# Windowed attention: one set of four probability transpositions a group, and scores on 64-row tiles

**Trace summary.** One profiled execution on the slowest core, in us unless ns is written; L12 is line 12 of the kernel. 1 busy time (PEld: TensorE's weight loads), 2 busy tenths in 40 slices (PEclk: granted clock), 3 DMA queues, 4 the chain that ended last, 5 costly groups with the idle time before them and its releaser, 6 DMA issues. The chain is left out here.

```text
span 3659.1 us, 127418 instructions
## 1 busy us (share of the span) xinstructions
PE 3488.3 (95%) x51726; PEld 2482.9 (68%) x51726; DVE 3380.6 (92%) x5653; ACT 2975.8 (81%) x5323; POOL 2576.1 (70%) x3343
## 2 busy tenths in 40 slices
PE   0799999999999999999999999999799999999999
PEld 0588888888888878788888888888444444444444
DVE  9799999999999999999999999999699888888887
ACT  0799999999999989899999999998577777777774
POOL 1677777777777777677777777777555666665654
PEclk9999999999999999999999999999899999999999
DMA  9344444444434433333333333333333433443332
GB/s 396 109 136 124 115 132 133 119 121 133 131 118 123 127 87 101 84 104 104 97 90 104 104 94 94 104 101 83 119 140 145 155 155 146 154 155 144 154 155 84
DMA packets 497157, 464.06 MB, mean 127 GB/s; under 512 B 10176, under 2 KB 469824, under 8 KB 478144
## 3 DMA queue, kind: packets, MB, share of 16 engines
q1 hardware_dynamic: 496576, 455.92, 39.2%
HBM read 321.40 MB, written 134.48 MB: 125 GB/s over the span
## 5 line engine op out<-in xcount | busy, mean ns | idle before, releaser
L1080 POOL TENSOR_TENSOR sb_tf<-sb_cf 128x1024 f32<-128x1024 f32 x256 | 610.1, 2384 | 415.8 <-DVE sb_tl L1061 386.4
L527 PE MATMUL ps_t<-sb_ident,sb_d 128*108 128x128 f32 x4096 | 662.6, 284 | 8.2 <-ACT sb_pt L752 7.1
L574 PEld LDWEIGHTS ps_s<-sb_kf,sb_qb 128*64 128x64 f32 x16384 | 519.2, 138 | 170.4 <-issue 166.2
L703 DVE TENSOR_TENSOR sb_qb<-ps_q,sb_own_head 128x1024 f32<-128x1024 f32 x512 | 621.0, 1213 | 10.5 <-PE ps_q L509 10.4
L835 POOL TENSOR_TENSOR sb_erel<-sb_brel 128x288 f32<-128x288 f32 x512 | 351.2, 686 | 381.4 <-DVE sb_brel L645 379.7
L966 PE MATMUL ps_c<-sb_th,sb_wc_h 128*128 128x512 f16 x1536 | 586.7, 382 | 23.9 <-DVE sb_tl L1061 23.8
L574 PE MATMUL ps_s<-sb_kf,sb_qb 128*64 128x54 f32 x16384 | 585.8, 225 | 1.6 <-DVE sb_scores L676 1.6
L966 PE MATMUL ps_c<-sb_tl,sb_wc_h 128*128 128x512 f16 x1536 | 585.5, 381 | 0.0
L966 PE MATMUL ps_c<-sb_th,sb_wc_l 128*128 128x512 f16 x1536 | 585.3, 381 | 0.0
L865 POOL TENSOR_TENSOR sb_zl<-sb_zf,sb_zh 128x396 f16<-128x396 f32 x512 | 480.8, 939 | 78.1 <-ACT sb_zh L818 78.0
L851 POOL TENSOR_TENSOR sb_prod<-sb_rel,sb_shift 128x192 f32<-128x192 f32 x1024 | 502.5, 512 | 0.0
(11 more groups left out here) (136 smaller groups left out, 8282.4 us busy)
## 6 DMA issues: line engine op xcount, KB each, us to landing
sb_xb<-rows SPq DMA_DIRECT2D x128, 780.0 KB, 7.3
sb_xc<-x SPq DMA_DIRECT2D x64, 1280.0 KB, 5.3
sb_x<-rows SPq DMA_DIRECT2D x128, 512.0 KB, 4.0
x<-sb_x SPq DMA_DIRECT2D x128, 512.0 KB, 3.8
out<-sb_oc SPq DMA_DIRECT2D x64, 1024.0 KB, 3.9
sb_abuf<-rows SPq DMA_DIRECT2D x16, 2048.0 KB, 11.7
sb_st<-rows SPq DMA_DIRECT2D x64, 512.0 KB, 5.1
sb_raw<-wconv SPq DMA_DIRECT2D x1, 576.0 KB, 3.8
```

The source lines that it names most:

```text
L527: last = pe.transpose(ps_t[0:KV, wj * 128:(wj + 1) * 128], d[:, at:at + KV], ident[:])
L574: last = pe.matmul(s_at, qb[:, qc:qc + QB], kf[:, kc:kc + KR], start=True, stop=True)
L703: dve.tensor_tensor(view(qb, 0, 128, vh * QBW + p * NW * QB, [[QB, NW], [QN, HEADS], [1, QN]]), view(ps_q, 0, 128, 0, [[QN, NW], [0, HEADS ...
L1080: pool.tensor_tensor(tf[:, k * TF:(k + 1) * TF], view(cf, 0, 128, c0 + ra * W, [[2 * W, PAIRROWS], [1, W]]), view(cf, 0, 128, c0 + rb * W, ...
```

**Starting point.**

| | before |
|---|---|
| median of the runs | 3661.32 us |
| profiled execution, span | 3659.1 us |
| PE busy | 3488.3 us (95%), 51726 instructions |
| DVE busy | 3380.6 us (92%) |
| ACT busy | 2975.8 us (81%) |
| POOL busy | 2576.1 us (70%) |
| L527 transpositions | 4096, 284 ns each |
| L574 scores | 16384 records, 225 ns each |
| L588 values | 3 x 2048 records, 219 ns each |
| L703 query layout | 512, 1213 ns each |
| L752 and L770 copies to `pt` | 512 each, 583 and 586 ns |
| granted TensorE clock | 0.9 or more of full speed in all but one of 40 slices (0.8) |

**Computes.**

```python
# layer 0; x is (2, 128, 256, 256), float32; windows of 8x8 queries, 12x12 keys, 4 heads of 32
x = x + attention(_gn(x))
# layer 1: 3x3 convolution on the tiles of 32x32 with any value above 1e-6
x = x + conv3x3(_gn(x) * tile_mask) + bias

# attention
qkv = jnp.einsum('bchw,oc->bohw', x, W_qkv)
q, k, v = jnp.split(qkv, 3, axis=1)
...
q = q * SCALE
attn = jnp.einsum('bnd,bmd->bnm', q, k)
attn = attn + rel_pos_emb(q, rel_height, rel_width) + FIXED_MASK
attn = jax.nn.softmax(attn, axis=-1)
out = jnp.einsum('bnm,bmd->bnd', attn, v)
...
return jnp.einsum('bchw,oc->bohw', out, W_out)
```

**Change tried.** The transpositions of a group become four of 128 columns by 128, instead of eight of 108 by 128: each has two slots of 64 columns, for two windows. The lower 64 partitions of `pt` then hold keys of the group's first two windows, the upper ones those of the last two; the other halves of the operand are zeros written once at the start. ScalarE copies 64 and 60 partitions of 512 columns. The values are computed in two parts of 64 and 60 keys (12 before, 24 after), and the output sums over 124 rows. The queries are laid out in two blocks (head parity), not four, and each score matmul becomes two, one for the 64 rows of heads 0 and 1, one for those of heads 2 and 3, with 32 columns each.

```diff
--- before.py
+++ after.py
@@ -40,12 +40,19 @@
 PJ = (UW + 2 * PAD) // 2
 PLANE = PJ * KS
 QP = QS * UW // 2
-KV = KS * (GW * QS + 2)
 WK = KS * QS
 PAIRS = 2 * GW
-DSLOT = KV + WK
+
+
+HK = 64
+HSTEP = 2 * WK
+HKS = (HK, KS * (GW * QS + 2) - HSTEP)
+KV = HK + HKS[1]
+SLABS = PAIRS // 2
+DLO = SLABS // 2 * 2 * HK + WK
 QB = C // 2
-QBW = QB * PAR * NW
+QW = 2 * QN
+QBW = QW * PAR * NW
 
 
 CROWS = 8
@@ -92,7 +99,7 @@
         ident = sb("ident", 128, F32)
         gsum = sb("gsum", 128, F32)
         shift = sb("shift", 2 * QS, F32)
-        own_head = sb("own_head", HEADS, F32)
+        own_head = sb("own_head", 2, F32)
         edge = sb("edge", 2 * STRIPS, F32)
         amax = sb("amax", 3, F32)
         amax_all = sb("amax_all", 3, F32)
@@ -262,7 +269,7 @@
         KU = PAR * NW * KR
         kf = sb("kf", 2 * KU, F32, early)
         qb = sb("qb", 2 * QBW, F32, early)
-        DB = PAIRS * DSLOT
+        DB = SLABS * 2 * HK
         d = sb("d", 2 * DB, F32, early)
         xb = sb("xb", 2 * ZR * LC, F32, early)
         first_loaded = [ctx.enter_context(nc.semaphore(f"b_x_loaded{h}")) for h in range(2)]
@@ -515,16 +522,14 @@
                                          start=(c == 0), stop=(c == 2))
                     last.then_inc(sem["k_mm"], 1)
 
-                def transposes(m, par, py):
-
-                    if py == 0:
-                        pe.wait_ge(sem["norm_done"], m + 1)
-                        need(pe, sem["pt1_done"], m)
-                    else:
-                        pe.wait_ge(sem["pt0_done"], m + 1)
-                    for wj in range(GW):
-                        at = par * DB + (py * GW + wj) * DSLOT - WK * wj
-                        last = pe.transpose(ps_t[0:KV, wj * 128:(wj + 1) * 128], d[:, at:at + KV], ident[:])
+                def transposes(m, par):
+
+                    pe.wait_ge(sem["norm_done"], m + 1)
+                    need(pe, sem["pt0_done"], m)
+                    need(pe, sem["pt1_done"], m)
+                    for slab in range(SLABS):
+                        at = par * DB + slab * 2 * HK
+                        last = pe.transpose(ps_t[:, slab * 128:(slab + 1) * 128], d[:, at:at + 2 * HK], ident[:])
                     last.then_inc(sem["t_mm"], 1)
 
                 def spare_ps_y(u, g, n):
@@ -568,13 +573,16 @@
                                 py, wj = divmod(pr, GW)
                                 for px in range(2):
                                     p, w = 2 * py + px, GW * g + wj
-                                    s_at = ps_s[g % 2][px * QB:(px + 1) * QB, pr * KR:(pr + 1) * KR]
-                                    qc = ub * QBW + (p * NW + w) * QB
+                                    qc = ub * QBW + (p * NW + w) * QW
                                     kc = ub * KU + (p * NW + w) * KR
-                                    last = pe.matmul(s_at, qb[:, qc:qc + QB], kf[:, kc:kc + KR], start=True, stop=True)
+                                    for hp in range(2):
+                                        own = slice(hp * 2 * DH, (hp + 1) * 2 * DH)
+                                        at = px * QB + hp * QW
+                                        last = pe.matmul(ps_s[g % 2][at:at + QW, pr * KR:(pr + 1) * KR],
+                                                         qb[own, qc:qc + QW], kf[own, kc:kc + KR], start=True, stop=True)
                             last.then_inc(sem["s_mm"], 1)
                         if on(n - 3, GT):
-                            transposes(n - 3, (g - 3) % 2, 0)
+                            transposes(n - 3, (g - 3) % 2)
                         ahead = 1 if g < 3 else 2
                         if on(u + ahead, UNITS):
                             project(n, (g + 1) % PAR, slot + ahead, u + ahead)
@@ -585,9 +593,10 @@
                             need(pe, sem["vf_done"], m)
                             for p in range(PAR):
                                 for c, (z, w) in enumerate(PRODUCTS):
-                                    last = pe.matmul(ps_v[0:KV, p * C:(p + 1) * C],
-                                                     z_at(z, vslot, p, GW * WK * vg, [[1, KV]]),
-                                                     w[:, 2 * C:3 * C], start=(c == 0), stop=(c == 2))
+                                    for hi, keys in enumerate(HKS):
+                                        last = pe.matmul(ps_v[hi * HK:hi * HK + keys, p * C:(p + 1) * C],
+                                                         z_at(z, vslot, p, GW * WK * vg + hi * HSTEP, [[1, keys]]),
+                                                         w[:, 2 * C:3 * C], start=(c == 0), stop=(c == 2))
                             last.then_inc(sem["v_mm"], 1)
                         spare_ps_y(u, g, n)
                         if on(n - 4, GT):
@@ -601,12 +610,10 @@
                                 for hd in range(HEADS):
                                     o_at = ps_o[DH * hd:DH * hd + DH, p * 64:(p + 1) * 64]
                                     v_at = vf[0:KV, par * 512 + p * C + DH * hd:par * 512 + p * C + DH * hd + DH]
-                                    p_at = view(pt, 0, KV, par * 1024 + py * 512 + px * QB + hd * QN,
-                                                [[128, GW], [1, QN]])
+                                    p_at = view(pt, 0, KV, par * 1024 + py * 128 + px * QB + hd * QN,
+                                                [[512, 2], [256, 2], [1, QN]])
                                     last = pe.matmul(o_at, v_at, p_at, start=True, stop=True)
                             last.then_inc(sem["o_mm"], 1)
-                        if on(n - 3, GT):
-                            transposes(n - 3, (g - 3) % 2, 1)
                         if on(u - 2, UNITS):
 
                             if g == 0:
@@ -623,6 +630,9 @@
             def _(dve):
                 dve.memset(zrow[:], 0.0)
                 dve.memset(ones[:], 1.0)
+                for half in range(2):
+
+                    dve.memset(view(pt, (1 - half) * HK, (2 - half) * HK, half * 512, [[1024, 2], [1, 512]]), 0.0)
                 for slot in range(2):
 
                     last = dve.memset(view(zf, 0, 128, slot * PAR * PLANE + (slot % 2) * (PJ - 1) * KS,
@@ -700,9 +710,9 @@
                             if p == 0:
                                 need(dve, sem["s_mm"], (v - 1) * GROUPS)
                             dve.wait_ge(sem["q_mm"], v * PAR + p + 1)
-                            dve.tensor_tensor(view(qb, 0, 128, vh * QBW + p * NW * QB, [[QB, NW], [QN, HEADS], [1, QN]]),
-                                              view(ps_q, 0, 128, 0, [[QN, NW], [0, HEADS], [1, QN]]),
-                                              view(own_head, 0, 128, 0, [[0, NW], [1, HEADS], [0, QN]]), ALU.mult
+                            dve.tensor_tensor(view(qb, 0, 128, vh * QBW + p * NW * QW, [[QW, NW], [QN, 2], [1, QN]]),
+                                              view(ps_q, 0, 128, 0, [[QN, NW], [0, 2], [1, QN]]),
+                                              view(own_head, 0, 128, 0, [[0, NW], [1, 2], [0, QN]]), ALU.mult
                                               ).then_inc(sem["qb_done"], 1)
                         if g in (1, 2) and on(u - 3, UNITS):
 
@@ -747,9 +757,9 @@
                         n = u * GROUPS + g
                         b0, b1 = g % 2, 1 - g % 2
                         if on(n - 3, GT):
-                            act.wait_ge(sem["t_mm"], 2 * (n - 3) + 1)
+                            act.wait_ge(sem["t_mm"], n - 2)
                             need(act, sem["o_mm"], n - 4)
-                            act.copy(pt[0:KV, b1 * 1024:b1 * 1024 + 512], ps_t[0:KV, :]).then_inc(sem["pt0_done"], 1)
+                            act.copy(pt[0:HK, b1 * 1024:b1 * 1024 + 512], ps_t[0:HK, :]).then_inc(sem["pt0_done"], 1)
                         ahead = 1 if g < 3 else 2
                         if on(u + ahead, UNITS):
                             evict_parts(u + ahead, (slot + ahead) % 2, (g + 1) % PAR)
@@ -766,8 +776,7 @@
                                      view(ps_o, 0, 128, 0, [[GW * QN, PAR], [1, GW * QN]])
                                      ).then_inc(sem["of_done"], 1)
                         if on(n - 3, GT):
-                            act.wait_ge(sem["t_mm"], 2 * (n - 2))
-                            act.copy(pt[0:KV, b1 * 1024 + 512:b1 * 1024 + 1024], ps_t[0:KV, :]
+                            act.copy(pt[HK:KV, b1 * 1024 + 512:b1 * 1024 + 1024], ps_t[HK:KV, :]
                                      ).then_inc(sem["pt1_done"], 1)
                         if on(n - 1, GT):
                             act.wait_ge(sem["sub_done"], n)
@@ -838,8 +847,8 @@
                                                ALU.add).then_inc(sem["e_done"], 1)
                         if on(n - 2, GT):
                             pool.wait_ge(sem["rcp_done"], n - 1)
-                            need(pool, sem["t_mm"], 2 * (n - 3))
```

(5 more changed lines are left out.)

**Estimate beforehand.** TensorE (4.82 us a group), with VectorE as full, was taken to bound, ScalarE (4.4 us) next. 4.82 less 4.45, some 0.37 us, times 512 gives 190 us, less 20 for waiting: about 170 saved, 3490 us, range 3425 to 3600.

**After the run.** New time over old: 0.9875, so faster.

The changed kernel takes 3615.3 us (median of 4 runs, 3610.5 to 3620.2), against 3660.9 us for the kernel before: a ratio of 0.9875, with a 95% interval of 0.9861 to 0.9889, or 46 us saved. The forecast was 3490 us, 170 us saved.

A forecast was written before the change was run, and what follows sets the result against it.

The forecast's parts named there:

- What TensorE's work costs: TensorE's work in each of the 512 groups: it falls from 4.82 us to about 4.4 to 4.5 us.
- the scores: Score matmuls on TensorE: 64 records take 0.9 to 1.2 us a group against 1.07, so -0.1 to +0.1 us.
- the set of transpositions that is gone: Transpositions on TensorE: one set of four goes, 0.12 us each, which saves 0.49 us a group.
- the values with their switch of tile: Value matmuls on TensorE: 12 records become 24 of half the width; 0.1 us added for that and the tile switch.
- the 0.60 expected: Query expansion on VectorE: it halves from 1.21 to 0.61 us a group, which leaves VectorE 4.3 us.
- The step that failed: Whole group loop: the saving of 4.82 less 4.45, some 0.37 us, counts in all 512 groups, 190 us.
- gave 20 us back: Group loop: TensorE and ScalarE, within 0.1 us of each other, wait by turns; 20 us off the 190 us saving.
- ScalarE's work (4.4 us a group): ScalarE's evictions in each group: all stay, 268/300 of about 4.9 us, so 4.4 us and the next limit.
- The rivals on the slow side: Score matmuls on TensorE: two ways to a slower kernel, near 3960 us (10%) and near 4550 us (5%).
- the small score tiles don't overlap: Score matmuls: each of 64 keeps the old 33 ns, net +0.6 us a group, near 3960 us; chance 10%.
- they run one by one because they write one bank: Score matmuls: head pairs share a PSUM bank, 64 records take 3.2 us, net +1.7 us a group, near 4550 us; 5%.

**Why the prediction was wrong.**

**What TensorE's work costs was right.** The forecast was that TensorE needs 4.4 to 4.5 us a group instead of 4.82; a group in which nothing interferes takes 4.40 us. By the records (medians, each from the first record of one kind to the first of the next), the scores went from 1.07 to 0.90 us in an undisturbed group (expected: 0.1 us either way), the set of transpositions that is gone saves 0.48 us (expected 0.49), and the values with their switch of tile cost 0.12 us more (expected 0.1); the final projection costs 0.10 us more, which was not foreseen: its second record starts 0.32 us after the first, not 0.22. VectorE lost 0.53 us of the 0.60 expected, and does not bound: it is busy 1927.0 of the 2300 us from 300 to 2600.

**The step that failed: that TensorE, freed of work, would run at that pace.** The forecast took 512 times the saving of a group and gave 20 us back, for TensorE and ScalarE waiting for one another; it put the supply of instructions at nothing. The mean period is 4.767 us, 0.365 above the undisturbed one, which is 187 us over 512 groups; 13 us of such excess were there before (4.85 against 4.83). Of the 187 us, some 105 are stops inside runs of equal matmuls and some 63 are the longer stretch from scores to transpositions.

**The main cause: TensorE's instructions come late.** The change replaces few large matmuls by many small ones, and each record has a weight load besides: 72206 matmul records against 51726. TensorE's instruction packets are 16 KB each (9.37 MB in 572) and came every 4.2 us (median) in place of 6.6. The profile counts them on the same 16 DMA engines as the data. When the input loads fill the engines for some 4 us, the packet comes up to 7.7 us after the one before it. In the kernel before packets came up to 10.7 us apart and that was early enough (no gap); at the new pace TensorE runs dry inside a run of matmuls: 83 gaps, 97 us in 2300. Of these, 77 end 1.15 to 1.65 us after a packet's end, and 77 come within 12 us of the issue of an input load. That this is the cause and no coincidence is shown by cutting and holding back the loads, with the same work on every engine: the changed kernel went from 3615.3 to 3575.9 us and its gaps from 97 to 23 us, while the kernel before, given the same edit, stayed at 3662. With the scores as large matmuls again (32 records a group, not 64) and the rest of the change kept, the kernel took 3581.9 us, faster than the full change although its scores are 0.17 us a group longer; the scores part alone, put on the kernel before, took 3635.1 us and brought 43 us of gaps to a kernel that had none.

The Trainium skill (Runtime: NRT & Kernel Launch, Instruction fetch mechanics) says that the sequencer fetches its instructions by its own DMA queue in blocks of 16 KiB, 256 instructions, and calls the cost of crossing a block mostly hidden. The packet size agrees with the 16 KB here. "Mostly hidden" holds for the kernel before, and not for the changed one, where the measured gaps decide.

**The second cause: one set of transpositions waits for both copies.** With two sets, each had its own copy to wait for, and the sets lay half a group apart. The single set needs `ps_t` free of both halves, and the second copy sat late in ScalarE's order. The prediction counted ScalarE's work (4.4 us a group) and not the place of that copy; it gave 20 us for all such waiting. This wait alone costs 0.12 us in the mean, some 60 us over 512 groups (the stretch from scores to transpositions has a median of 0.14 us and a mean of 0.26). Moving the second copy directly behind the first brought 36 us alone (3579.2 us, four runs from 3564.3 to 3596.8), and the mean stretch fell to 0.14 us.

**Together** the two edits, the loads held back and the copy moved, gave 3501.7 us, 114 of the 125 us between the changed kernel and the forecast of 3490. So most of the missing gain is accounted for: the saving was there on TensorE, and was lost to late instructions and to the order of ScalarE's copies. Between the edits alone (39 and 36 us) and together (114 us) lie 39 us that either loss could claim, because a group held up by one hides the other: with the loads alone spread, the stretch from scores to transpositions grew to 0.35 us.

**The rivals on the slow side did not occur.** They were that the small score tiles don't overlap (10%, near 3960 us) or that they run one by one because they write one bank (5%, near 4550 us). The tiles do overlap: 64 records take 0.97 us, 12 to 13 ns from one to the next. The Trainium skill (TensorEngine Tiling, Restrictions and Gotchas) says that different row tiles cannot access one PSUM bank simultaneously; the head pairs write one bank from different row tiles here, and the runs show no sign of the 3.2 us that one after the other would have cost. Whether the accesses alternate below what the trace resolves was not tried.

**What stays open:** the remaining 0.15 us a group of the kernel with both edits, of which its 43 gaps (40 us in 2300) are about half. ScalarE is busy 2002.7 of the 2100 us from 300 to 2400 (95%) in that kernel, and no run tells its part from that of the late instructions. Whether the packets wait for the DMA engines themselves or for the memory behind them is not shown. Shorter or later bursts were not tried, and how many packets ahead TensorE's stream is fetched was not measured.

**What to carry to other kernels.**

Where an engine is to be made faster by splitting its instructions, count its instructions per microsecond as well as its columns: divide the span by the instruction queue's packets, and compare their distance with the longest stretch in which data fills the DMA engines (here 4.2 us between packets and 4 us of data; at 6.6 us between packets there was no gap). A mean period above that of an undisturbed group says that something is lost; here idle time "issue" inside a run of equal matmuls was the sign that it was instructions. And when two passes through a buffer become one, look at where the last reader of the buffer stands in its engine's order.

**What the runs showed of the hardware.**

- A run of TensorE matmuls without any wait can stop for 0.5 to 2.6 us when the instruction packet comes late; in the 83 such gaps of the changed kernel it resumed 1.4 us (median) after the packet's end.
- Switching from 128-column to 64-column tiles between the key and the value projections cost 0.09 us (from the last key record to the first value record 0.167 us before, 0.261 us after).
- Score matmuls on four tiles of 64 by 32 go at 12 to 13 ns a record (64 in 0.90 us with the switch that follows), against 30 ns on two tiles of 128 by 64 (32 in 1.07 us); per group the small ones are 0.17 us shorter, although there are twice as many.
